# Linear attention with layernorm and dense layer: a new order of the matmuls in the last two periods and the tail

## What was changed

One output chunk (the last of tile 13) is left out of period 14 and stands at the head of period 15. The dense matmuls of period 15 are spread over all its 32 substeps. In period 15 the xn matmuls of the first two chunks of tile 14 come ahead of all with y; in the tail this is so for three chunks of tile 15, of which eight matmuls stand between the last two pairs of numerators. Tile 15's chunks use four banks in turn, the two A and two of QF, in place of two. The waits of the other engines follow the new numbering of the chunks.

```diff
@@ -68,40 +68,36 @@
     return max([j + 1 for j in range(at) if order[j][2] == order[at][2]], default=0)
 
 
-def dense_groups(s):
-
-    out = []
-    if s + 1 < NT:
-        out += [("q", oc, 8) for oc in range(NC)]
-    if s >= 1:
-        out += [("o", oc, 16) for oc in range(NC)]
-    return out
-
-
-def dense_base(s):
-
-    return 32 + sum(len(dense_groups(i)) for i in range(s))
-
-
-def dense_before(s, u):
-
-
-    many = sum(g[2] for g in dense_groups(s))
+def output_ops(t, chunks, ahead):
+
+
+    first = [("o", t, oc, k) for oc in chunks[:ahead] for k in range(8)]
+    first += [("o", t, oc, k) for oc in chunks[:ahead] for k in range(8, 16)]
+    return first + [("o", t, oc, k) for oc in chunks[ahead:] for k in range(16)]
+
+
+def dense_ops(s):
+
+
+
     if s == NT:
-        return 0
+        return output_ops(NT - 1, range(NC), 3)
     if s == NT - 1:
-        return many * max(0, u - 8) // 24
-    return many * u // 32
-
-
-def groups_ending(s, u):
-
-    out, at = [], 0
-    for g, (kind, oc, k) in enumerate(dense_groups(s)):
-        at += k
-        if dense_before(s, u) < at <= dense_before(s, u + 1):
-            out.append((g, kind, oc))
-    return out
+        return output_ops(NT - 3, [7], 0) + output_ops(NT - 2, range(NC), 2)
+    q = [("q", s + 1, oc, k) for oc in range(NC) for k in range(8)]
+    return q + output_ops(s - 1, range(NC - 1 if s == NT - 2 else NC), 0)
+
+
+def dense_at(s, u):
+
+    ops = dense_ops(s)
+    return ops[len(ops) * u // 32:len(ops) * (u + 1) // 32]
+
+
+LAST_K_OF = {"q": 7, "o": 15}
+
+DENSE_INDEX = {g: 40 + i for i, g in enumerate(
+    [op[:3] for s in range(1, NT + 1) for op in dense_ops(s) if op[3] == LAST_K_OF[op[0]]])}
 
 
 def xn_count(t, c):
@@ -190,6 +186,13 @@
         CX = banks[6:8]
         QF = banks[2:6]
         NUM = banks[6:8]
+
+        def dense_bank(kind, t, oc):
+
+            if kind == "o" and t == NT - 1:
+                at = DENSE_INDEX["o", NT - 1, 0] % 2
+                return (A[at], A[1 - at], QF[0], QF[1])[oc % 4]
+            return A[DENSE_INDEX[kind, t, oc] % 2]
 
 
         cf_in = sem("cf_in")
...
@@ -381,10 +383,10 @@
             x_tile(1)
             for s in range(1, NT):
                 if s + 3 < NT:
-                    gp.wait_ge(p_dn, dense_base(s + 1))
+                    gp.wait_ge(p_dn, DENSE_INDEX["o", s - 1, 7] + 1)
                     xn_tile(s + 3)
                 if s + 1 < NT:
-                    gp.wait_ge(v_dn, dense_base(s + 1))
+                    gp.wait_ge(v_dn, DENSE_INDEX["o", s - 1, 7] + 1)
                     x_tile(s + 1)
 
 
@@ -549,7 +551,7 @@
                 if s < 2:
                     pe.wait_ge(v_dn, middle_index("gn"[s], p) + 1)
                 else:
-                    pe.wait_ge(v_dn, dense_base(s - 1) + p + 1)
+                    pe.wait_ge(v_dn, DENSE_INDEX["q", s, p] + 1)
                 if P >= 1:
                     pe.wait_ge(a_qp, 4 * P)
                 else:
@@ -580,55 +582,64 @@
                 if fc == 1:
                     mm.then_inc(p_num, 1)
 
-            def dense(s, k):
-
-                at = 0
-                for g, (kind, oc, many) in enumerate(dense_groups(s)):
-                    if k < at + many:
-                        break
-                    at += many
-                D_ = dense_base(s) + g
-                i = k - at
+            def dense(kind, t, oc, k):
+
+                D_ = DENSE_INDEX[kind, t, oc]
+                if k == 0 and kind == "o" and t == NT - 1 and oc >= 2:
+
+                    if oc < 4:
+                        pe.wait_ge(a_qp, 32 * NT)
+                    else:
+                        pe.wait_ge(v_dn, D_ - 3)
+                elif k == 0:
+                    pe.wait_ge(v_dn, D_ - 1)
+                bank = dense_bank(kind, t, oc)
                 if kind == "q":
-                    if i == 0:
-                        pe.wait_ge(v_dn, D_ - 1)
-                    q_matmul(s + 1, oc, i, D_ % 2)
+                    mm = pe.matmul(bank[:], W3[:, k, 128 * oc:128 * (oc + 1)],
+                                   xn2[t % 4][:, k, :], start=(k == 0), stop=(k == 7))
+                    if k == 7:
+                        mm.then_inc(p_dn, 1)
                     return
-                t = s - 1
-                if i == 0:
-                    pe.wait_ge(v_dn, D_ - 1)
-                    if s == 1 and oc == 0:
-                        pe.wait_ge(wp_in, 16)
-                if i < 8:
-                    pe.matmul(A[D_ % 2][:], W2[:, i, 128 * oc:128 * (oc + 1)],
-                              xn2[t % 4][:, i, :], start=(i == 0), stop=False)
+                if t == 0 and oc == 0 and k == 0:
+                    pe.wait_ge(wp_in, 16)
+                if k < 8:
+                    pe.matmul(bank[:], W2[:, k, 128 * oc:128 * (oc + 1)],
+                              xn2[t % 4][:, k, :], start=(k == 0), stop=False)
                 else:
-                    if oc == 0 and i == 8:
-                        pe.wait_ge(v_y, 16 * s)
-                    mm = pe.matmul(A[D_ % 2][:], W1[:, i - 8, 128 * oc:128 * (oc + 1)],
-                                   yT[t % 2][:, i - 8, :], start=False, stop=(i == 15))
-                    if i == 15:
+                    if oc == 0 and k == 8:
+                        pe.wait_ge(v_y, 16 * (t + 1))
+                    mm = pe.matmul(bank[:], W1[:, k - 8, 128 * oc:128 * (oc + 1)],
+                                   yT[t % 2][:, k - 8, :], start=False, stop=(k == 15))
+                    if k == 15:
                         mm.then_inc(p_dn, 1)
 
-            for s in range(NT + 1):
+            for s in range(NT):
                 for u in range(32):
                     m = 32 * s + u
-                    if s < NT:
-                        if u % 4 == 0:
-                            q_features(m // 4)
-                        if s == 0:
-                            for op in middle_steps()[32 + u]:
-                                middle(*op)
-                            if u < 4:
-                                context(32 * NT + u)
-                        else:
-                            for k in range(dense_before(s, u), dense_before(s, u + 1)):
-                                dense(s, k)
-                    if m >= 4 and m - 4 < 32 * NT:
+                    if u % 4 == 0:
+                        q_features(m // 4)
+                    if s == 0:
+                        for op in middle_steps()[32 + u]:
+                            middle(*op)
+                        if u < 4:
+                            context(32 * NT + u)
+                    else:
+                        if u == 0 and s + 1 < NT:
+                            pe.wait_ge(xn_in[(s + 1) % 4], 16 * ((s + 1) // 4 + 1))
+                        for op in dense_at(s, u):
+                            dense(*op)
+                    if m >= 4:
                         numerator(m - 4)
-                if s == NT:
-                    for k in range(128):
-                        dense(s, k)
+
+            last = dense_ops(NT)
+            numerator(32 * NT - 4)
+            numerator(32 * NT - 3)
+            for op in last[:8]:
+                dense(*op)
+            numerator(32 * NT - 2)
+            numerator(32 * NT - 1)
+            for op in last[8:]:
+                dense(*op)
 
 
         def vector_program(ve):
...
@@ -859,18 +869,20 @@
                                 middle_out(kind, g, bank)
                         if u == 3:
                             context_out(8 * NT - 1)
-                    elif s < NT:
-                        for g, kind, oc in groups_ending(s, u):
-                            dense_out(s, g, kind, oc)
+                    else:
+                        for kind, t, oc, k in dense_at(s, u):
+                            if k == LAST_K_OF[kind]:
+                                dense_out(kind, t, oc)
 
                     P = 8 * s + u // 4
-                    if u % 4 == 0 and 2 <= P < 8 * NT + 2:
+                    if u % 4 == 0 and P >= 2:
                         y_out(2 * (P - 2) + 1)
-                    if u % 4 == 2 and 1 <= P < 8 * NT + 1:
+                    if u % 4 == 2 and P >= 1:
                         y_out(2 * (P - 1))
-                if s == NT:
-                    for oc in range(NC):
-                        dense_out(s, oc, "o", oc)
+            for H in range(16 * NT - 3, 16 * NT):
+                y_out(H)
+            for oc in range(NC):
+                dense_out("o", NT - 1, oc)
 
 
         def scalar_program(ac):
```

More of the change, by code:

```diff
@@ L316, in sync_program @@
             for s in range(1, NT + 1):
-                first = dense_base(s) + (8 if s < NT - 1 else 0)
                 for oc in range(NC):
-                    sp.wait_ge(v_dn, first + oc + 1)
+                    sp.wait_ge(v_dn, DENSE_INDEX["o", s - 1, oc] + 1)
                     sp.dma_start(outT[128 * oc:128 * (oc + 1), T * (s - 1):T * s],
@@ L827, in y_out, with dense_out @@
```

(24 more changed lines are left out.)

## What the kernel has to compute

```python
xn = _layernorm(x)                                   # x: 8 x 8192 x 1024
q, k, v = xn @ Wq + bq, xn @ Wk + bk, xn @ Wv + bv   # 16 heads of 64
q_prime = jnp.exp(jnp.einsum('bnhd,df->bnhf', q, wq_feat))   # 256 features
k_prime = jnp.exp(jnp.einsum('bnhd,df->bnhf', k, wk_feat))
k_sum = k_prime.sum(axis=1)
D_inv = 1.0 / (jnp.einsum('bnhf,bhf->bnh', q_prime, k_sum) + 1e-06)
context = jnp.einsum('bnhf,bnhd->bhfd', k_prime, v)
out = jnp.einsum('bnhf,bhfd,bnh->bnhd', q_prime, context, D_inv)
x = x + (out @ Wproj + bproj) + (xn @ W.T + b + (xn @ V_r) @ C.T)
```

## Where the time went without the edit

| what | value |
|---|---|
| timed runs | 1595.03, 1768.16 and 1881.43 us |
| the profiled execution, its own time | 1594.43 us |
| span of its slowest core (all cores 1586.7 to 1592.9) | 1592.9 us |
| mean granted TensorE clock, die 0 and die 1 | 0.987, 0.987 |
| TensorE matmul busy | 1526.9 us, 96% |
| ScalarE busy | 947.4 us, 59% |
| VectorE busy | 798.4 us, 50% |
| TensorE in the chain that ended last | 91% |

### Its profile

The page is one execution under the profiler, slowest core; times in us unless marked ns, Lnnn a source line. Parts: engine busy times, 40 slices in busy tenths (PEclk is TensorE's granted clock), DMA queues, the critical chain, the costliest instruction groups (busy, mean ns, idle before and its releaser), DMA issues.

```text
span 1592.9 us, 27895 instructions; the slowest of 8 cores (1586.7 to 1592.9 us)
## 1 busy us (share of the span) xinstructions
PE 1526.9 (96%) x8304; PEld 695.3 (44%) x8304; DVE 798.4 (50%) x1389; ACT 947.4 (59%) x1721; POOL 63.8 (4%) x82
## 2 busy tenths in 40 slices
PE   4876999999999999999999999999999999999998
PEld 2433555555555555552444444444444444444333
DVE  4463766666666665246444444444434443444332
ACT  4434555555555555566666666666666666666671
POOL 2000000000000000000000000000000000000000
PEclk9888999999999999999999999999999999999999
DMA  9938544444444443233232233223322331232121
GB/s 175 266 93 185 160 146 146 146 147 146 146 147 146 146 146 114 66 75 106 73 113 87 86 113 113 79 94 111 116 71 95 113 120 62 105 113 93 56 90 66
DMA packets 71837, 186.05 MB, mean 117 GB/s; under 512 B 8432, under 2 KB 16624, under 8 KB 69904
## 3 DMA queue, kind: packets, MB, share of 16 engines
q1 hardware_dynamic: 43408, 108.09, 21.0%
q0 software_dynamic: 28288, 76.19, 17.5%
HBM read 142.95 MB, written 50.39 MB: 121 GB/s over the span
## 4 chain that ended last, share of the span: by engine, by line
PE 91%; DMA 3%; DVE 2%; ACT 2%; issue 1%; SPq 0%; DVEq 0%; ACTq 0%
PE ps L603 14%; PE ps L608 14%; PE ps L460 14%; PE ps L503 14%; PE ps L453 13%; PE ps L577 7%; PE ps L427 6%; PE ps L559 4%; PE ps L405 4%; DMA rows_scratch<-rr 2%; DMA xtok<-x_rows 1%; DVE stat L729 1%; DVE stat L645 0%; PE ps L523 0%; ACT kp L953 0%
## 5 line engine op out<-in xcount | busy, mean ns | idle before, releaser
L892 ACT ACTIVATE kp<-ps 128x512 bf16<-128x512 f32 x512 | 271.5, 598 | 195.9 <-PE ps L405 195.8
L829 DVE TENSOR_TENSOR vaug<-ps,rb 64x512 bf16<-64x512 f32 x256 | 175.7, 686 | 261.9 <-ACT rb L968 261.4
L963 ACT ACTIVATE rb<-ps 64x512 f32<-64x512 f32 x256 | 151.4, 592 | 225.9 <-PE ps L577 225.6
L460 PE MATMUL ps<-W,xn 128*128 128x512 bf16 x1024 | 266.0, 385 | 14.2 <-DVE vaug L695 14.2
L953 ACT ACTIVATE kp<-ps 128x512 bf16<-128x512 f32 x512 | 264.3, 602 | 6.0 <-PE ps L559 3.0
L453 PE MATMUL ps<-xn,W 128*128 128x512 bf16 x1024 | 264.0, 384 | 0.4 <-DVE xn L746 0.4
L608 PE MATMUL ps<-vaug,W 128*128 128x512 bf16 x1024 | 262.2, 380 | 0.0
L427 PE MATMUL ps<-kp,vaug 128*128 128x256 bf16 x1024 | 196.3, 274 | 9.3 <-DVE ctxacc L710 8.7
L577 PE MATMUL ps<-kp,xtok 128*128 128x512 bf16 x512 | 193.6, 380 | 6.2 <-DVE vaug L829 6.1
L968 ACT ACTIVATE rb<-rb 64x512 f32<-64x512 f32 x256 | 160.8, 628 | 39.6 <-ACT rb L963 3.4
L850 DVE SCALAR_TENSOR_TENSOR ctxacc<-ps,bsum_sb,xb 128x512 f32<-128x512 f32 x128 | 96.2, 751 | 148.7 <-PE ps L608 148.7
(11 more groups left out here) (58 smaller groups left out, 998.4 us busy)
## 6 DMA issues: line engine op xcount, KB each, us to landing
xb<-xT POOLq DMA_DIRECT2D x16, 2048.0 KB, 14.0
outT<-ctxacc SPq DMA_DIRECT2D x128, 256.0 KB, 2.0
xtok<-x_rows SPq DMA_DIRECT2D x14, 2048.0 KB, 12.5
xb<-xT SPq DMA_DIRECT2D x28, 1024.0 KB, 17.7
xn_scratch<-xn POOLq DMA_DIRECT2D x32, 512.0 KB, 5.7
xn<-xn_scratch POOLq DMA_DIRECT2D x8, 1024.0 KB, 9.4
vaug<-xn_scratch POOLq DMA_DIRECT2D x8, 1024.0 KB, 9.5
rb<-rows_scratch SPq DMA_DIRECT2D x14, 512.0 KB, 6.5
```

The lines of the kernel that those rows point to most:

```text
L460: mm = pe.matmul(A[g % 2][:], xnb[s % 2][:, dc, 128 * tc:128 * (tc + 1)], W2[:, dc, 512 * vh:512 * (vh + 1)], start=(dc == 0), stop=(dc == 7))
L829: ve.tensor_mul(yT[t % 2][sl, h // 2, :], NUM[H % 2][sl, :], rb[sl, 2 + (H // 2) % 2, :]).then_inc(v_y, 1)
L892: ac.activation(kp[n % 8][:], KF[n % 4][:], AF.Exp).then_inc(a_kp, 1)
L963: ac.activation(rb[o:o + 64, (H // 2) % 2, :], NUM[H % 2][64 - o:128 - o, :], AF.Ln, bias=1e-6).then_inc(a_ln, 1)
```

## Measured

Change in run time: -0.58%.

The changed kernel takes 1584.26 us (median of 20 runs) against 1595.13 us for the kernel before (20 runs on the same chip). The ratio is 0.9942, with a 95% interval of 0.9926 to 0.9957: 0.58% less, by 1595.1 x 0.0058 about 9.3 us (6.9 to 11.8). The medians differ by 10.9 us. In six of the 20 runs before and one of the 20 after, the cores of a die ran at a lower clock and the time came out over 1.5% longer; the ratio leaves such runs out, and so do the medians from here on, 1594.79 us before and 1584.21 us after, 10.6 us apart. The ratio shows less than these medians because it counts the profiled execution of the changed kernel, 1601.69 us; without that one the means are 10.2 us apart.

The account below looks back on a forecast made before the run. TensorE was taken to bound the kernel except at two places; of 10.2 us lost there and somewhat more, nearly all, 11 us, was to return, taking 1594.4 us to 1583.5 us, range 1580 to 1591.

Parts of the forecast that it names:

- the prediction's loss: From 1509.37 us to TensorE's end: 80.2 us holding 324 matmuls, 70.0 us, so 10.2 us lost and somewhat more.
- the head of the last period is paced by ScalarE: First eight substeps of the last period: ScalarE's exponentials and reciprocals set the pace; windows 1509 to 1518 us lose 4.7 us.
- and somewhat more: Last period and tail: loss beyond 10.2 us because feature matmuls on two halves overlap; no size given.
- almost all comes back: Last period and tail: nearly all the lost TensorE time returns, 11 us; the last eviction and store stay.
- the moved chunk matters: Head of last period: one chunk, 16 matmuls, 3.45 us, moves there from the period before; no separate gain stated.
- 8 and 16 xn matmuls cover the waits for the last two heads: Kernel end: 8 then 16 xn matmuls, 1.7 and 3.5 us, stand over the waits for the last two heads.
- some tenths lost again: Head pairs: ScalarE has a tenth of slack against TensorE's work, so some tenths of a us may be lost again.
- ScalarE's 4.9 us: Per head pair: ScalarE's eight operations, about 0.6 us each, must fit into about 5.3 us of TensorE work.
- The strongest way to slower: Last period: ScalarE's work doesn't fit, every pair stalls, half clock for 208 matmuls, 45 us added, 1628 us; slower chance 0.02.
- The clock: Granted clock falls to 0.67 in the last period's first eight substeps and 0.56 after the wait for the last y.
- 1.7 us behind each of the two places: Filler run's expectation: clock stays 1.00 behind the waits, about 1.7 us regained each; 130.3 us against 133.7 for the stretch.

## Afterwards

### Why the prediction was right, and what of it was mis-sized

The prediction said 1583.5 us (1580 to 1591), with 11 us to be gained. Measured were 1584.3 us and 10.9 us between the medians of all runs, 10.6 between those without the runs at a lower clock, 9.3 by the ratio (6.9 to 11.8).

The main cause of the gain: TensorE bounds this kernel, and the change gives it real matmuls in two places where it stood idle waiting for ScalarE and VectorE, the first eight substeps of the last period and the last numerators. No work was removed. From the start of period 14 to the last matmul, core 7 took 133.7 us before and 122.5 us after. With only the two periods in their old order the stretch took 7.1 us longer than with the whole change, with only the tail in its old order 2.4 us longer, and the whole difference is 9.4 us by the medians of the eight cores. The idle pieces of the kernel before, core 7 (in brackets the idle time and what ended it; L577 are numerators, L559 feature matmuls):

```profile
1512.00 0.59 PE L577 MATMUL ps<-kp,xtok 128*128 128x512 bf16 x2 [1.49 <-DVE vaug L829]
1513.18 0.61 PE L559 MATMUL ps<-kt,cstb_sb 64*128 64x512 bf16 x4 [0.59 <-ACT kp L953]
1515.47 0.59 PE L577 MATMUL ps<-kp,xtok 128*128 128x512 bf16 x2 [1.68 <-DVE vaug L829]
1516.87 1.01 PE L577 MATMUL ps<-kp,xtok 128*128 128x512 bf16 x2 [0.81 <-DVE vaug L829]
1518.05 1.04 PE L559 MATMUL ps<-kt,cstb_sb 64*128 64x512 bf16 x4 [0.17 <-ACT kp L953]
...
1559.66 0.59 PE L577 MATMUL ps<-kp,xtok 128*128 128x512 bf16 x2 [2.13 <-DVE vaug L829]
```

The stretch differed by core before: 131.8 to 131.9 us on five, and 133.6 to 133.9 on three where the clock had been low for longer, so the change took 9.3 to 11.4 us off. That the whole time fell by more than the 9.4 us fits with its being the slowest core's, but no trace here shows it. To this extent the number was helped by luck: the prediction's loss was counted on core 7, one of the three, and on one of the five the same count gives 1.8 us less.

Point by point:

- That the head of the last period is paced by ScalarE and loses about 5 us in three windows of 3 us: right. With the last two periods alone in their old order, windows at clock 0.50 with 6 matmuls in 3 us return. The prediction put the loss of the last period and the tail at 10.2 us "and somewhat more", since it counted feature matmuls like all others. Four of them take 0.54 us, and with a pause of 0.1 us ahead 0.64, instead of 0.86, which makes the loss about 12 us by the same count (80.2 - 70.0, and 8 groups x 0.2 us on top). The Trainium skill, TensorEngine Tiling (Array Packing), "Key Properties", says that tiles of the array work independently, so that two 64-row matmuls can run side by side; the trace agrees, with four of them in 0.54 us against 0.86 for four over all 128 rows.
- That almost all comes back: right. TensorE's end came 80.2 us after the start of period 15 before and 72.5 us after, with 16 more matmuls (3.45 us) in it: 11.1 us regained of the 12. Nearly all of what was not is one wait, of 0.65 us.
- That the moved chunk matters, not only the spreading: right, though the prediction gave it no price. With that chunk left in period 14 and all else as changed, TensorE waits 1.92 us for the last y of the tile before, and the stretch is 2.4 us longer.
- That 8 and 16 xn matmuls cover the waits for the last two heads: right. Both waits are gone; with the tail alone in its old order they are 1.32 and 0.73 us. What the step missed is the wait one pair of numerators earlier: 0.65 us is left ahead of the numerators before those eight matmuls. It is not in the timeline of the kernel before, whose head pairs were 6.0 us long. Now a pair is 5.4 us, and in it ScalarE's queue is this, core 7:

```profile
1540.74 0.59 ACT L975 ACTIVATE rb<-ps 64x512 f32<-64x512 f32 x1 [0.55 <-PE ps L579]
1541.47 0.63 ACT L980 ACTIVATE rb<-rb 64x512 f32<-64x512 f32 x1
1542.12 2.07 ACT L965 ACTIVATE kp<-ps 128x512 bf16<-128x512 f32 x4
1544.21 0.59 ACT L975 ACTIVATE rb<-ps 64x512 f32<-64x512 f32 x1
1544.95 0.63 ACT L980 ACTIVATE rb<-rb 64x512 f32<-64x512 f32 x1
```

These numerators may write their bank only when the product y of the head two before has been made from it. The Ln and Exp for that product (the last two lines) stand behind four exponentials of the last feature group, and the product itself (0.68 us from 1545.69) behind them. This is the "some tenths lost again" of the prediction: its size was right, and ScalarE's 4.9 us did fit into the 5.4. How near the limit was: with 16 dense matmuls in a pair and not 18, TensorE took 4.96 us for it, ScalarE had no slack left, and this wait was 1.07 us.
- The strongest way to slower, a stall in every pair and half the clock for the period (1628 us): did not occur. No pair of the changed kernel's last period has a wait, and the clock is 1.00 in its windows shown. Its price was also added up otherwise than said: 1628 is 1583.5 + 45, with the two waits shortened; on top of the unshortened ones it is 1594.4 + 45, 1639 us.
- The clock: the prediction named its fall but did not price it apart. It is the smaller part. The kernel before with useless matmuls in its idle time kept the clock at 1.00 on all cores and took 131.3 us for the stretch, against 133.7 on core 7 and 131.9 on core 2. So waiting (131.3 - 122.5 = 8.8 us, of which 0.65 may be the added matmuls' own) is the main part, and the lower clock behind it gave 0.5 to 2.6 us by core, or up to 0.65 more. I had expected 1.7 us behind each of the two places, from the core that set the end; that core was one of those with the longest spells of low clock.

Of the tail's 2.4 us the banks have a part: with two banks, and so two chunks ahead and not three, it is 0.9 us longer, from a wait of 0.73 us for y, and no chunk waits for an eviction. One thing stays open: of the 7.1 us of the two periods 2.4 are the moved chunk's, and the other 4.7 were not divided between the even spreading and the xn matmuls ahead in the last period.

### What to carry to other kernels

Where TensorE is the bound, look for the stretches in which the other engines set the pace because nothing independent is left for it, and move work there that was done earlier than it had to be; the chunk kept back here cost nothing where it left (that period became 3.46 us shorter, its own 3.45) and filled a wait where it landed. Put the half of an accumulation that depends on nothing ahead of the half that waits, and count both in time: 8 matmuls (1.7 us) were too few for the last y and 16 (3.5 us) enough. The extra banks paid by what they allowed to start early, which the trace tells by the wait that is gone.

### What the runs showed of the hardware

The clock fell although no single idle piece of TensorE was longer than 1.68 us: in the kernel before, core 7, the pieces at the head of period 15 were 1.49, 0.59, 1.68, 0.81 and 0.17 us with groups of 2 and 4 matmuls between them, and the granted clock went to 0.50 at 1518 to 1521 us and was 1.00 again at 1524:

```profile
1518.00:1521.00 3.00, 2.95 (x9) 0.90 (x10) 0.89 (x2) 2.66 (x5) 0.00 (x0) 0.50 0.50 195
1524.00:1527.00 3.00, 3.00 (x17) 1.09 (x16) 1.34 (x2) 1.42 (x3) 0.00 (x0) 1.00 0.05 20
```

The Trainium skill, TensorE: Matmul & The Clock Gate, "A second HAM failure mode: psum-queue depth-cycling", describes a kernel in which short idles between groups of matmuls, while they cycle through PSUM banks, make the clock go back and forth between half and full; the trace agrees as to the short idles, with that 0.50 and 1.00, though here it was ScalarE and VectorE that they waited for.

The same waits did not cost every core the same. With the tail alone in its old order, gaps of 0.65 and 1.32 us left five cores at 1.00 and took core 3 to 0.67, for 0.75 us; in the kernel before, three cores took 38.79 us from the last head pair on and five 37.99. Useless matmuls in the gaps made all eight cores agree within 0.04 us. Since the slowest core sets the time, a kernel that leaves TensorE idle near its end can pay for the core that fares worst.
